# Query maxima of a head by one-column matmuls, spread together with the key maxima in one matmul

## What was changed

The query sums are taken as the key sums are: for each of the 8 blocks of 128 tokens a one-column matmul over the nope part and one over the rope part, summed in one column of PSUM (step 25). VectorE takes the maximum of the 8 columns and writes it into the second half of a diagonal of 256 columns (step 26). One matmul with ones spreads both diagonals (step 28), one reduction gives both maxima, and two small operations the bound (step 29).

```diff
@@ VectorE
-                            e.tensor_scalar(kdiag[:], ident_bf[:], kmax[:], None, ALU.mult).then_inc(v_kd, 1)
+                            e.tensor_scalar(kdiag[:, 0:128], ident_bf[:], kmax[:, 0:1], None, ALU.mult).then_inc(v_kd, 1)
...
                         if i == 26:
+                            e.wait_ge(t_qq, t + 1)
+                            e.reduce_max(kmax[:, 1:2], av_ps[0][:, 0:8], axis=AX.X).then_inc(v_qx, 1)
+                            e.wait_ge(v_qx, t + 1)
+                            e.tensor_scalar(kdiag[:, 128:256], ident_bf[:], kmax[:, 1:2], None, ALU.mult
+                                            ).then_inc(v_qd, 1)
+
+                        if i == 29:
                             e.wait_ge(t_kb, t + 1)
-                            e.reduce_max(grow[:, 9:10], av_ps[0][:, 0:128], axis=AX.X).then_inc(v_kg, 1)
+                            e.reduce_max(grow[:, 10:12], av_ps[0][:, 0:256].rearrange("p (a n) -> p a n", a=2),
+                                         axis=AX.X).then_inc(v_kg, 1)
                             e.wait_ge(v_kg, t + 1)
-                            e.tensor_tensor(grow[:, 12:13], grow[:, 9:10], grow[:, 8:9], ALU.add).then_inc(v_kk, 1)
-                        if i == 28 or i == 30:
-                            n = (i - 28) // 2
-                            e.wait_ge(t_qq, t * 2 + n + 1)
-                            e.reduce_max(grow[:, 10 + n:11 + n], av_ps[0][:], axis=AX.X).then_inc(v_qx, 1)
-                        if i == 30:
-                            e.wait_ge(v_qx, 2 * t + 2)
-                            e.tensor_tensor(grow[:, 13:14], grow[:, 10:11], grow[:, 11:12], ALU.max).then_inc(v_qm, 1)
-                            e.wait_ge(v_qm, t + 1)
+                            e.tensor_tensor(grow[:, 12:13], grow[:, 10:11], grow[:, 11:12], ALU.add).then_inc(v_kk, 1)
                             e.wait_ge(v_kk, t + 1)
-                            e.tensor_tensor(grow[:, 13:14], grow[:, 13:14], grow[:, 12:13], ALU.add).then_inc(v_gs, 1)
-                            e.wait_ge(v_gs, t + 1)
-                            e.tensor_scalar(grow[:, t % 2:t % 2 + 1], grow[:, 13:14], -0.5 * SCALE, None, ALU.mult
-                                            ).then_inc(v_row, 1)
+                            e.tensor_scalar(grow[:, t % 2:t % 2 + 1], grow[:, 12:13], grow[:, 8:9], -0.5 * SCALE,
+                                            ALU.add, ALU.mult).then_inc(v_row, 1)
@@ TensorE
-                        if i == 24:
-                            e.wait_ge(v_kd, t + 1)
+                        if i == 25:
+                            e.wait_ge(s_qsn, t + 1)
+                            e.wait_ge(s_qsr, t // 2 + 1)
                             if t % 2 == 0:
                                 e.wait_ge(v_pm, t + 2)
                             elif h >= 0:
                                 e.wait_ge(v_o, 2 * h + 1)
-                            e.matmul(av_ps[0][:, 0:128], ones_bf[:], kdiag[:], start=True, stop=True,
+                            for k in range(TSO):
+                                c = slice(k * 128, k * 128 + 128)
+                                e.matmul(av_ps[0][:, k:k + 1], qsqn[:, c], ones_bf[:, 0:1], start=True, stop=False,
+                                         skip_group_check=True)
+                                m = e.matmul(av_ps[0][:, k:k + 1], qsqr[:, c], sel_bf[:, w * 128:w * 128 + 1],
+                                             start=False, stop=True, skip_group_check=True)
+                            m.then_inc(t_qq, 1)
+                        if i == 28:
+                            e.wait_ge(v_kd, t + 1)
+                            e.wait_ge(v_qd, t + 1)
+                            e.matmul(av_ps[0][:, 0:256], ones_bf[:], kdiag[:], start=True, stop=True,
                                      skip_group_check=True).then_inc(t_kb, 1)
-                        if i == 26 or i == 28:
-                            n = (i - 26) // 2
-                            c = slice(n * 512, n * 512 + 512)
-                            if n == 0:
-                                e.wait_ge(s_qsn, t + 1)
-                                e.wait_ge(s_qsr, t // 2 + 1)
-                                e.wait_ge(v_kg, t + 1)
-                            else:
-                                e.wait_ge(v_qx, 2 * t + 1)
-                            e.matmul(av_ps[0][:], ones_bf[:], qsqn[:, c], start=True, stop=False,
-                                     skip_group_check=True)
-                            e.matmul(av_ps[0][:], sel_bf[:, w * 128:w * 128 + 128], qsqr[:, c], start=False,
-                                     stop=True, skip_group_check=True).then_inc(t_qq, 1)
```

More of the change, by code:

```diff
@@ L130, in build_program @@
         rl = at("rl", [128, 512], F32, 149.53125)
-        kdiag = at("kdiag", [128, 128], BF16, 151.53125)
-        kmax = at("kmax", [128, 1], F32, 151.78125)
+        kdiag = at("kdiag", [128, 256], BF16, 152.03125)
+        kmax = at("kmax", [128, 2], F32, 151.78125)
         wqn = [at(f"wqn{i}", [128, QRC * ND], BF16, 170.53125 + 8 * i) for i in range(2)]
@@ L183, in build_program @@
         t_qq, v_row = sem("t_qq"), sem("v_row")
-        v_kk, v_qx, v_qm, v_gs = sem("v_kk"), sem("v_qx"), sem("v_qm"), sem("v_gs")
+        v_kk, v_qx, v_qd = sem("v_kk"), sem("v_qx"), sem("v_qd")
         t_v, s_v = sem("t_v"), sem("s_v")
@@ L574, in vector_program @@
                             e.wait_ge(t_ks, (t + 1) * 8)
-                            e.reduce_max(kmax[:], av_ps[1][:, 0:32], axis=AX.X).then_inc(v_kx, 1)
+                            e.reduce_max(kmax[:, 0:1], av_ps[1][:, 0:32], axis=AX.X).then_inc(v_kx, 1)
                             e.wait_ge(v_kx, t + 1)
@@ L713, in scalar_program @@
                             if t >= 1:
-                                e.wait_ge(t_qq, t * 2)
+                                e.wait_ge(t_qq, t)
                             e.activation(qsqn[:], qnopeT[t % 2][:], AF.Square).then_inc(s_qsn, 1)
```

## What the kernel has to compute

```python
xn  = layernorm(x)
q_c = rmsnorm(xn @ w_qa);  q = q_c @ w_qb            # per head: q_nope (128), q_rope (64)
k_c, k_rope = split(xn @ w_kva); kv = rmsnorm(k_c) @ w_kvb   # per head: k_nope (128), v (128)
scores = (query @ key.T) * 192 ** -0.5               # rotary embedding on the rope parts
out = x + (softmax(scores) @ v) @ w_o + xn @ (U * S @ V.T).T
```

## Where the time went without the edit

| | before |
|---|---|
| median of 3 timed runs | 3836.09 us (3672.39 to 3882.66) |
| the profiled execution's own time | 3322.95 us, span 3321.3 us |
| TensorE (PE) busy | 3209.2 us, 97% |
| VectorE (DVE) busy | 1688.2 us, 51% |
| ScalarE (ACT) busy | 1643.6 us, 49% |
| chain that ended last | PE 87%, ACT 5%, DVE 3%, issue 3% |
| TensorE's idle time before scores (line 871) | 68.3 us, of it 62.3 us for an exponential (line 736) |
| mean granted TensorE clock, all cores | 0.997 to 0.998 |

### One profiled run, no edit

One profiled execution on the slowest core, in us unless ns is written; L12 is line 12 of the kernel. 1 busy time (PEld: TensorE's weight loads), 2 busy tenths in 40 slices (PEclk: granted clock), 3 DMA queues, 4 the chain that ended last, 5 costly groups with the idle time before them and its releaser, 6 DMA issues.

```text
span 3321.3 us, 59155 instructions; the slowest of 8 cores (3318.0 to 3321.3 us)
## 1 busy us (share of the span) xinstructions
PE 3209.2 (97%) x20889; PEld 1544.9 (47%) x20889; DVE 1688.2 (51%) x2260; ACT 1643.6 (49%) x2004; POOL 135.1 (4%) x183
## 2 busy tenths in 40 slices
PE   5999999999999999999999999999999999999999
PEld 4888644444444444444444444444444433444444
DVE  1444712147667666766766676667667773000000
ACT  0111100067777777777777777777777772000000
POOL 1000000000000000000000000000000000000000
PEclk9999999999999999999999999999999999999999
DMA  9966063311221220220221212202202246576651
GB/s 155 168 108 104 7 97 75 53 20 24 23 23 16 31 23 12 27 31 12 23 28 19 23 15 31 23 12 28 29 12 23 34 106 149 121 143 140 149 133 58
DMA packets 166762, 191.98 MB, mean 58 GB/s; under 512 B 107728, under 2 KB 130512, under 8 KB 159568
## 3 DMA queue, kind: packets, MB, share of 16 engines
q0 software_dynamic: 131760, 130.17, 28.4%
q1 hardware_dynamic: 34720, 58.02, 5.8%
HBM read 285.29 MB, written 24.64 MB: 93 GB/s over the span
## 4 chain that ended last, share of the span: by engine, by line
PE 87%; ACT 5%; DVE 3%; issue 3%; DMA 1%; POOL 0%; another core or an unknown queue 0%; ACTq 0%; DVEq 0%; POOLq 0%
PE sps L1054 13%; PE sps L871 12%; PE avps L899 11%; PE fps L809 8%; PE sps L882 7%; PE fps L932 7%; PE fps L975 6%; PE fps L943 5%; ACT PT L736 4%; PE sps L752 4%; PE sps L751 3%; PE sps L1062 3%; PE fps L956 3%; PE fps L753 2%; DVE acc L533 1%
## 5 line engine op out<-in xcount | busy, mean ns | idle before, releaser
L533 DVE TENSOR_TENSOR acc<-acc,PT 128x1024 f32<-128x1024 f32 x896 | 1096.8, 1224 | 447.8 <-ACT PT L736 430.6
L736 ACT ACTIVATE PT<-sps,grow 128x1024 bf16<-128x1024 f32 x1024 | 1101.8, 1110 | 397.9 <-PE sps L882 357.1
L871 PE MATMUL sps<-qnopeT,knopeT 128*128 128x512 bf16 x2048 | 555.9, 378 | 68.3 <-ACT PT L736 62.3
L899 PE MATMUL avps<-PT,V1h 128*128 128x512 bf16 x2048 | 604.0, 378 | 0.3 <-ACT PT L736 0.3
L871 PEld LDWEIGHTS sps<-qnopeT,knopeT 128*128 128x128 bf16 x2048 | 180.2, 97 | 364.8 <-issue 203.3
L751 PE MATMUL sps<-w_kva_bf,X 128*128 128x290 bf16 x1024 | 296.0, 289 | 33.7 <-DMA X<-xb 27.9
L975 PEld LDWEIGHTS fps<-wkvb,k_cnT 128*128 128x128 bf16 x4096 | 250.4, 98 | 165.3 <-issue 105.9
L975 PE MATMUL fps<-wkvb,k_cnT 128*128 128x128 bf16 x4096 | 313.4, 220 | 0.6 <-ACT V1h L726 0.6
L882 PE MATMUL sps<-qropeM,ropeP 64*128 64x512 bf16 x2048 | 310.0, 381 | 0.0
L752 PE MATMUL sps<-w_kva_bf,X 128*128 128x290 bf16 x1024 | 298.5, 291 | 0.0
L629 DVE TENSOR_TENSOR stage<-sps,xres 128x512 f32<-128x512 f32 x64 | 44.3, 692 | 498.3 <-PE sps L1062 276.6
(11 more groups left out here) (134 smaller groups left out, 2447.6 us busy)
## 6 DMA issues: line engine op xcount, KB each, us to landing
X<-xb POOLq DMA_DIRECT2D x15, 2048.0 KB, 24.6
wo<-w_o POOLq DMA_DIRECT2D x7, 4096.0 KB, 30.6
wcol<-wcols POOLq DMA_DIRECT2D x20, 1024.0 KB, 9.0
xres<-x SPq DMA_DIRECT2D x64, 256.0 KB, 3.8
out<-stage SPq DMA_DIRECT2D x64, 256.0 KB, 3.1
wqn<-w_qb POOLq DMA_DIRECT2D x32, 384.0 KB, 9.1
wkvb<-w_kvb POOLq DMA_DIRECT2D x32, 256.0 KB, 7.6
qropeM<-qrot SPq DMA_DIRECT2D x64, 128.0 KB, 2.3
```

Source lines behind the costliest of these rows:

```text
L533: e.tensor_tensor(a[:], a[:], PT[g % 4][:], ALU.add).then_inc(v_add, 1)
L736: e.activation(PT[g % 4][:], s_ps[g % 2][:], AF.Exp, scale=SCALE, bias=grow[:, h % 2:h % 2 + 1]).then_inc(s_exp, 1)
L871: e.matmul(s_ps[gg % 2][:, v * 512:v * 512 + 512], knopeT[h % 2][:, k:k + 128], qnopeT[h % 2][:, q], start=True, stop=False)
L899: i = e.matmul(av_ps[qc][:], V1h[h % 2][:, k:k + 128], PT[g % 4][:, u * 512:u * 512 + 512], start=(p == 0 and u == 0), stop=(p == 15 and u ...
```

## Expected

TensorE (97% busy) was the limit: 0.36 us a head saved, 12 us in 32 heads, plus 0 to 15 us from VectorE. Taken as 0.35 to 0.7% off 3836 us: about 3817 us, range 3630 to 3885 us.

## Timing with the edit

The kernel needs nearly the same time, 0.34% less.

Over nine runs each, the kernel before takes 3324.84 us (median; 3322.38 to 3882.66) and the changed one 3311.76 us (3309.83 to 3649.07). The ratio is 0.9966, 95% interval [0.9955, 0.9976]: about 11 us less, clear of the noise and far inside 2%. The three timed runs that stood before the prediction, with their median of 3836 us, are slow ones, which the comparisons leave out: no clock was recorded for them, but a later run of the same kernel, of 3881 us, had a granted TensorE clock of 0.81 on four cores, where runs near 3323 us have about 0.997 on all eight.

The account below looks back on a forecast made before the run.

Parts of the forecast that it names:

- the level: Whole kernel time: 0.35 to 0.7% less than the earlier timed runs' 3836 us, about 3817 us as the likeliest.
- TensorE's saving: Query sums and spreading of maxima in each head: TensorE occupied 0.36 us less, 12 us in 32 heads.
- the key spread: Old kernel, each head: the 128-column matmul spreading the key maxima takes about 0.05 us, estimated by its columns.
- without a hole: Value projections, scores and PT·V matmuls in a head: they follow one another gapless, TensorE busy 97% of the span.
- The pace of the narrow matmuls: Query sums: four one-column matmuls of the key sums take 0.11 us, so 16 should take 0.44 us a head.
- VectorE's lighter work: Reductions and small operations in each head: at least 1 us less VectorE work, worth 0 to 15 us of kernel time.
- The hand-over: Step 28: TensorE waits for the second diagonal behind two exponentials and a row sum; 107 us, 3.2%; slower by over 2%: 0.07.

## Looking back

### Why the saving was forecast right and the time wrong

**The main cause.** The kernel became 0.34% faster (ratio 0.9966, interval 0.9955 to 0.9976), because the sums of the query squares occupy TensorE for 0.40 us a head in place of 0.86 us, in a stretch where TensorE is the limit. Its busy time fell by 11.8 us and the loop over the heads became 11.1 us shorter. Two runs that moved only TensorE's share show it: with the 16 one-column matmuls of a head done twice the gain was gone (ratio to before 1.0014), and with the wide matmuls of the old kernel done twice it took 0.88% longer (1.0088).

**The step that failed: the level.** The forecast scaled the saving to the 3836 us median of the first three timed runs and named 3817 us, with 3630 to 3885 us as the range. The time came out at 3311.76 us, outside of it. The profiled execution of before had taken 3322.95 us at a granted clock of 0.997 to 0.998 on all cores, and the median of nine runs of before, those three among them, is 3324.84 us. The forecast saw that profile and timed runs lay 15% apart, and took the timed ones as the level. The profiled execution, whose sums it used, was the right base: 12 us off 3323 us would have been 3311 us.

**TensorE's saving: the total was right, the working only in part.** The forecast counted 0.36 us a head: 0.86 us for the wide sums and 0.05 us for the key spread, less 0.44 us for 16 narrow matmuls, at the pace of the key sums, and 0.11 us for the joint spread. The trace showed 0.86, 0.06, 0.40 and 0.11 us, which would be 0.41 us. But the forecast also held that matmuls follow one another there without a hole, and there is one: the score matmuls of each two steps wait 0.13 us for an exponential (they take 0.99 us in place of 0.86 us), and matmuls ahead of them fill it for nothing. Before, the extra work lay ahead of three such pairs of steps and filled 0.32 us; after it lies ahead of two and fills 0.24 us. What is left is 0.33 us, and 28 of the 31 distances from one head to the next became 0.32 to 0.34 us shorter. The other three became 0.68, 0.68 and 0.87 us shorter, which lifts the average to the forecast's 0.36 us. That the sum came so near was partly luck: its prices made the saving 0.05 us too small, the hole that it left out made it 0.08 us too large, and three heads gained by more than it had counted.

**The pace of the narrow matmuls.** It was read from the four one-column matmuls of the key sums, 0.11 us, 27 ns each; sixteen in a row came to 25 ns. The loads of their weights have entries of 95 to 98 ns, but a matmul with its own load followed every 25 ns, so a load's length is not the pace. The Trainium skill states such a floor for matmuls by themselves (TensorE: Matmul & The Clock Gate, section "Back-to-back issue gap": about 25 ns for 1 to 64 columns); the trace shows the same pace for matmuls that each have a load of their own. The Trainium skill also gives a load a time by its columns (TensorE: Matmul & The Clock Gate, section "LDWEIGHTS (loading the stationary operand)": columns divided by 1.2, in ns), which for 128 columns is an estimate of 107 ns; the entries here are about a tenth shorter.

**VectorE: a bound that was too wide.** The forecast gave VectorE's lighter work 0 to 15 us, and the time that it named counted some of this. It brought nothing that the time shows. With 38.9 us of VectorE's work put back into the changed kernel, the ratio to before stayed at 0.997 [0.9958, 0.9982]; with the maxima of the old kernel cut to 8 of 512 columns, VectorE was busy 31 us less and the ratio was 1.0016 [0.9992, 1.004].

**The hand-over: the danger did not come.** The strongest way to slower was that TensorE would stand at step 28, before the matmul that spreads both maxima, until VectorE had written the second diagonal. In the timeline of one head that diagonal is done at 1524.4 us and its matmul starts at 1528.94 us, over 4 us later, and among TensorE's waits of the whole span none is for it. VectorE waits for the spread instead, 10.9 us in 31 times; with other work put in that place this wait fell to 0.3 us and the time stayed, so it costs nothing.

**What stays open.** Two of the three larger gains come with a wait of 0.30 us of TensorE for a row sum of VectorE that stood in two heads before and is gone after. It stood there also with the maxima of the old kernel cut, so it is not simply VectorE's load that brings it; what does was not tested. The first of the three, 0.87 us, is the making ready of head 0, in which no head is attended yet; the shorter maxima alone took 0.21 us off it in the old kernel, and the rest was not followed.

### What to carry to other kernels

Price a change on a full TensorE by the distance from start to start of the matmuls that it removes and adds, in the stage where they stand, less what fills holes that are there anyway, and take the neighbour engine's relief at zero unless a wait on that engine ends last there. Where the same instructions already stand elsewhere in the kernel, their pace there is a good price: 27 ns there, 25 ns here. A column sum over 128 partitions took 25 ns here as a one-column matmul with the data as weights, against 0.215 us for 512 columns with ones as weights, so that 4 blocks of 128 tokens took 0.10 us, about half as much. And when the timed runs and the profiled execution lie far apart, settle first which of them the profile's rows belong to.

### What was not expected of the hardware

A wait can hide between overlapping entries: TensorE stood 0.13 us inside four score matmuls, and the timeline shows the four as one entry of 1.15 us with no idle time ahead of the next. The chain of work that ended last showed it, by 0.99 us against 0.86 us for the same four matmuls. And 128x128 weight loads of 95 ns each, every one for a single streamed column, kept a pace of 25 ns.
